# Cumulated sums of a gated attention layer: from two fp32r matmuls on split parts to one fp32 matmul

## The chip, the core and the metric

The kernel runs on one core of a Trainium2 chip. Its metric is the device time of one execution in microseconds (us). TensorE (PE) multiplies matrices into PSUM; VectorE (DVE), ScalarE (ACT) and GpSimd (POOL) work elementwise; SyncE (SP) issues the DMAs. Each engine works off its own list of instructions in order, and semaphores set by hand hold the lists together. Three runs of the kernel before took 774.81, 778.25 and 778.7 us.

## The reference, cut to what matters

The reference is a block of three layers on `x` of 16 x 64 x 512: a quantised cross attention, a layer with cumulated sums and a gated feed-forward part, and a routed spline layer. The change lies in the middle layer:

```python
qkv = _rms(x) @ w_qkv.T
q, k, v = jnp.split(qkv, 3, axis=-1)
q = _rms(q)
k = _rms(k)
w = jnp.exp(k)
kv_cum = jnp.cumsum(w * v, axis=1)
w_cum = jnp.cumsum(w, axis=1)
y = jax.nn.sigmoid(q) * (kv_cum / (w_cum + 1e-06))
uv = y @ w_swiglu.T
u, g = jnp.split(uv, 2, axis=-1)
return x + u * jax.nn.silu(g) @ w_out.T
```

The sums run over the 64 positions of a sequence. Later in the block the signs of features choose one of 64 tiles per row, so rounding errors of `y` matter and the kernel works with nearly full fp32 throughout.

## The kernel before, in words

The 1024 rows are eight tiles (t = 0 to 7) of 128 rows, two sequences each. The kernel is three stages on the same engines: attention, cumulation (the middle layer up to `y`) and feed-forward with routing. In the trace the cumulation runs from about 370 us to 470 us.

A matmul that needs fp32 precision is written as three in fp32r, a type that one pass handles: each operand is split into a high part (a rounded copy) and a low part (the rest), and `split3` (L149 to L151) adds low x high, high x low and high x high. In the profile fp32r operands of a matmul are printed as f32, so fp32 and fp32r have to be told apart by their tiles. Tiles declared F32R are fp32r (`hT_h`, `hT_l`, `hid_h`, `hid_l`, `parts`, `yT_h`, `yT_l`, `tri_r`); `tri`, `ident`, `ones`, `xf`, `z`, `work` are plain fp32.

In the cumulation the tiles follow one another on all engines. One turn t of the loop is, on PE: `project(t,0)` and `project(t,1)` (k and q, 12 matmuls of 128 x 512 each), `cumulate(t-1)`, `turn(t+1)` (four transposes of the next normalised rows, L1282), `project(t,2)` (v), `turn_y(t-2)` (four transposes of `y`, L1267). A cumulated sum over rows is a matmul with a triangular matrix as the stationary operand. `cumulate(t)` makes two sums, of the weights `w_e` into bank `ps_w` and of the weighted values `wv` into bank `ps_wv`. Here the triangular matrix is exact in fp32r, so two parts suffice: L1257 takes the low part, L1258 the high part.

The parts are made on two engines. ACT computes `exp` of the same bank twice: L1377 in fp32 into `w_e`, L1380 rounded to fp32r into `sum_h[:,0]`. DVE's `weighted(t)` multiplies `wv` (L1229), subtracts for the low part of the weights (L1231), copies `wv` to fp32r (L1233) and subtracts for its low part (L1235). `sum_h` and `sum_l` are the buffers `hid_h` and `hid_l`, which the feed-forward stage uses later. There is one set of them, so L1380 waits until `cumulate` of the tile before is done.

After the sums, DVE makes the denominator (L1206, L1207), ACT its reciprocal by Ln and Exp (L1241, L1242), and DVE's `mixed` refines that and multiplies in the second sum (L1212, L1213, L1217), which gives `y(t)`. `cumulate(t)` waits for `y(t-1)`, since it overwrites `ps_w` and `ps_wv`. In DVE's list turn t is: `weighted(t-1)`, `y_low(t-3)` (L1221), `mixed(t-2)`, the norm's arguments for tile t (L1325), `hT_l` of tile t+1 (L1301), the root's Newton step (L106 to L109), `denominator(t-1)`. The turn t = 2 carries the last attention tile as well.

The last cumulation is in the next stage: PE runs `up(0)` (24 matmuls of the feed-forward), then `cumulate(7)`, `turn_y(6)`, `up(1)`, `turn_y(7)`, `up(2)`. The feed-forward weights are split too: ACT rounds a chunk (L1190, `chunk_high`), POOL subtracts (L1196, `chunk_low`), and `up(n)` waits for POOL's chunk n.

Of the kernel before, what the change touches and what calls it, by code (L numbers as in the profile page):

```python
# [14 lines left out]
F32R = mybir.dt.float32r  # L15
BF16 = mybir.dt.bfloat16
ALU = mybir.AluOpType
# [3 lines left out]
P = 128  # L21
# [4 lines left out]
T = B * N // P  # L26
# [15 lines left out]
def block_program(nc, a, out):  # L42
# [5 lines left out]
    def sb(s, name, shape, dt=F32):  # L48
        return s.enter_context(nc.sbuf_tensor(name, shape, dt))
# [4 lines left out]
    def sem(name):  # L54
        return ctx.enter_context(nc.semaphore(name))
# [115 lines left out]
    def f32(ap):  # L171
        return ap.bitcast(F32)
# [962 lines left out]
    y_sb = z[:, 4:6]  # L1135
    q_e = z[:, 6:8]
    w_e, wv, hn = (xf[:, i:i + 2] for i in range(0, 6, 2))
    tri_r = sb(pb, "tri_r", [P, P], F32R)

    hid_h = sb(pb, "hid_h", [P, 2, HALF], F32R)  # L1140
    hid_l = sb(pb, "hid_l", [P, 2, HALF], F32R)
    sum_h, sum_l = hid_h, hid_l
    yT_h = sb(pb, "yT_h", [P, KC, B * N], F32R)
    yT_l = sb(pb, "yT_l", [P, KC, B * N], F32R)
    pp = scope()
# [13 lines left out]
    s_rk = sem("s_rk")  # L1159
    s_we = sem("s_we")  # L1160
    s_wv = sem("s_wv")
    s_tri = sem("s_tri")
    s_wh = sem("s_wh")
    s_wvh = sem("s_wvh")
    s_sl = sem("s_sl")
    s_cum = sem("s_cum")
    s_den = sem("s_den")
    s_rec = sem("s_rec")
# [30 lines left out]
    def bank(t, n):  # L1199
        return ps_qkv[(3 * t + n) % 4]  # L1200
# [23 lines left out]
    def weighted(t):  # L1224
        nc.vector.wait_ge(s_we, 2 * t + 1)
        nc.vector.wait_ge(s_qkv, 3 * t + 3)
        if t >= 1:
            nc.vector.wait_ge(s_cum, 2 * t)
        nc.vector.tensor_tensor(wv[:, t % 2], bank(t, 2)[:], w_e[:, t % 2], ALU.mult).then_inc(s_wv, 1)  # L1229
        nc.vector.wait_ge(s_wh, t + 1)  # L1230
        nc.vector.tensor_tensor(sum_l[:, 0], w_e[:, t % 2], f32(sum_h[:, 0]), ALU.subtract).then_inc(s_sl, 1)  # L1231
        nc.vector.wait_ge(s_wv, t + 1)
        nc.vector.tensor_copy(sum_h[:, 1], wv[:, t % 2]).then_inc(s_wvh, 1)  # L1233
        nc.vector.wait_ge(s_wvh, t + 1)
        nc.vector.tensor_tensor(sum_l[:, 1], wv[:, t % 2], f32(sum_h[:, 1]), ALU.subtract).then_inc(s_sl, 1)  # L1235

    def reciprocal(t):
        nc.scalar.wait_ge(s_den, t + 1)
# [9 lines left out]

    def cumulate(t):

        if t == 0:
            nc.tensor.wait_ge(s_tri, 1)
        if t >= 1:
            nc.tensor.wait_ge(s_y, t)
        for i, bank_i in enumerate((ps_w, ps_wv)):
            nc.tensor.wait_ge(s_sl, 2 * t + i + 1)
            nc.tensor.matmul(bank_i[:], tri_r[:], sum_l[:, i], start=True, stop=False)  # L1257
            nc.tensor.matmul(bank_i[:], tri_r[:], sum_h[:, i], start=False, stop=True).then_inc(s_cum, 1)  # L1258

    def turn_y(t):  # L1260
        nc.tensor.wait_ge(s_y, t + 1)
# [36 lines left out]
    def cumulation_vector(v):  # L1298
        def turned(t):
            v.wait_ge(s_thi, t + 1)  # L1300
            v.tensor_tensor(hT_l[:, t % 2].rearrange("p c n -> p (c n)"), ps_t[:],  # L1301
                            f32(hT_h[:, t % 2]).rearrange("p c n -> p (c n)"), ALU.subtract).then_inc(s_tlo, 1)

        v.tensor_copy(tri_r[:], tri[:]).then_inc(s_tri, 1)
        turned(0)
        outputs_scale(T - 1)
        for t in range(T):

            if t >= 1:
                weighted(t - 1)  # L1310
            if t >= 3:
                y_low(t - 3)
            if t >= 2:
                mixed(t - 2)
            if t == 3:
                norm_roots(LATE)
            if t == 0:
                for go in outputs_steps():
                    go()
                outputs_codes(T - 1)  # L1320
            if t == 2:
                outputs_turned(T - 1, ps_y)

            v.wait_ge(s_sq, 2 * t + 2)
            dve.link(v.tensor_scalar(mse[:, t], ms[:, t], 1.0 / D, RMS_EPS, ALU.mult, ALU.add))  # L1325
            v.engine_nop().then_inc(s_ln, 1)
            if t + 1 < T:
                turned(t + 1)
            root_vector(rq[:, t], mse[:, t], rq0[:, t], rq1[:, t])
            dve.link(v.tensor_scalar(nrq[:, t:t + 1], rq[:, t, 1:2], -1.0, None, ALU.mult))  # L1330
            v.engine_nop().then_inc(s_rk, 1)
            if t >= 1:
                denominator(t - 1)
            if t == 2:
                outputs_projected(T - 1, ps_y)
                residual(T - 1)
                v.wait_ge(s_x1, T)
                row_stats(T - 1)
                norm_args(LATE, RMS_EPS)

    def cumulation_scalar(act):
        def turned(t):
            act.wait_ge(s_t, t + 1)
            if t >= 2:
                act.wait_ge(s_qkv, 3 * t - 3)
            nc.scalar.activation(hT_h[:, t % 2].rearrange("p c n -> p (c n)"), ps_t[:], ACT.Copy).then_inc(s_thi, 1)

        def square(t, i):
            act.wait_ge(s_qkv, 3 * t + i + 1)
            if t == 0 and i == 0:  # L1350
                act.wait_ge(s_xb, T)
            if t >= 1:
                act.wait_ge(s_sq, 2 * t - 1 + i)
            nc.scalar.activation(junk[:, i], bank(t, i)[:], ACT.Square, accum_out=ms[:, t, i:i + 1]).then_inc(s_sq, 1)

        turned(0)
        for t in range(T):
            if t >= 3:
                y_high(t - 3)
            if t >= 2:  # L1360
                reciprocal(t - 2)
            square(t, 0)
            if t == 3:
                norm_estimates(LATE)
            if t + 2 < T:
                norm(t + 2)
            if t == T - 1:
                chunk_high(0)
            square(t, 1)
            root_scalar(mse[:, t], rq0[:, t])  # L1370
            if t + 1 < T:
                turned(t + 1)
            act.wait_ge(s_rk, t + 1)
            if t >= 2:
                act.wait_ge(s_cum, 2 * t - 2)
                act.wait_ge(s_den, t - 1)
            nc.scalar.activation(w_e[:, t % 2], bank(t, 0)[:], ACT.Exp, scale=rq[:, t, 0:1]).then_inc(s_we, 1)  # L1377
            if t >= 1:
                act.wait_ge(s_cum, 2 * t)
            nc.scalar.activation(sum_h[:, 0], bank(t, 0)[:], ACT.Exp, scale=rq[:, t, 0:1]).then_inc(s_wh, 1)  # L1380
            nc.scalar.activation(q_e[:, t % 2], bank(t, 1)[:], ACT.Exp, scale=nrq[:, t:t + 1]).then_inc(s_we, 1)

    def cumulation_tensor(pe):
        def project(t, n):
            pe.wait_ge(s_tlo, t + 1)

            m = 3 * t + n - 4
            if m >= 0:
                tm, nm = m // 3, m % 3
                if nm == 0:  # L1390
                    pe.wait_ge(s_wh, tm + 1)
                elif nm == 1:
                    pe.wait_ge(s_we, 2 * tm + 2)
                else:
                    pe.wait_ge(s_wv, tm + 1)
            for c in range(KC):
                if t == 0 and n == 0:
                    pe.wait_ge(s_qwl, c + 1)
                ins = split3(bank(t, n)[:], hT_h[:, t % 2, c], hT_l[:, t % 2, c], qw_h[:, c, n], qw_l[:, c, n],
                             c == 0, c == KC - 1)  # L1400
            ins.then_inc(s_qkv, 1)

        for t in range(T):
            project(t, 0)
            project(t, 1)
            if t >= 1:
                cumulate(t - 1)
            if t + 1 < T:
                turn(t + 1)

            if t == 1:
                turn_outputs(T - 1, ps_y)
            project(t, 2)
            if t == 2:
                project_outputs(T - 1, ps_y)
            if t >= 2:
                turn_y(t - 2)
# [403 lines left out]
    def feed_forward_tensor(pe):  # L1821
        def up(n):
            half = n // FC
            pe.wait_ge(s_fl, n + 1)
            tok = slice(half * HALF, (half + 1) * HALF)
            for tgt, off, done, free in ((ps_g, KC * P, s_g, s_gate), (ps_u, 0, s_u, s_hid)):
                if n == 0:
                    pe.wait_ge(s_wv, T - 1)
                    pe.wait_ge(s_we, 2 * T if off == 0 else 2)
                if n == 1:  # L1830
                    pe.wait_ge(s_wh, T)
                    pe.wait_ge(s_wv, T)
                if n >= 2:
                    pe.wait_ge(free, n - 1)
                for k in range(KC):
                    w = slice(off + k * P, off + (k + 1) * P)
                    ins = split3(tgt[n % 2][:], f_h[:, n % NR, w], f_l[:, n % NR, w],
                                 yT_h[:, k, tok], yT_l[:, k, tok], k == 0, k == KC - 1)
                ins.then_inc(done, 1)
# [190 lines left out]
```

## Time and profile before

| what | value |
|---|---|
| median of three runs | 778.25 us |
| time of the profiled execution | 777.9 us |
| its span, first to last instruction | 776.1 us |
| mean granted TensorE clock | 0.958 |
| PE busy | 692.0 us (89%) |
| DVE busy | 502.0 us (65%) |
| ACT busy | 370.1 us (48%) |
| POOL busy | 316.8 us (41%) |
| share of PE in the chain that ended last | 73% |

The profiled execution lies 1.8 us above its span and 0.35 us below the median. The chain that ended last is the work found by going back from the last instruction, at each step to what released it; an instruction off that chain does not set the end. A busy matmul row overlaps its neighbours, because matmuls are pipelined: what one of them costs is the distance between the starts of two that follow each other, not its duration.

### The profile page before, as it was taken

The numbers are of one execution on the slowest core, as the hardware profiler recorded it, in microseconds if no ns is written. First come the engines' busy times: TensorE is split into PE (matmuls) and PEld (weight loads), VectorE is DVE, ScalarE is ACT, GpSimd is POOL, SyncE is SP. The second block draws the span as 40 slices with busy tenths as digits, with TensorE's granted clock in tenths as the row PEclk, the third lists the DMA queues.
The fourth block names the chain that finished last, engine by engine and source line by source line (L and its number), as shares of the span: only waits on it lengthen the run. The fifth ranks groups of instructions, "written<-read, shape, count | busy, mean of one in ns | idle before, by whom it ended". The sixth has DMA issues, their size and how long they took to land.

```text
span 776.1 us, 12198 instructions
## 1 busy us (share of the span) xinstructions
PE 692.0 (89%) x4618; PEld 561.9 (72%) x4618; DVE 502.0 (65%) x873; ACT 370.1 (48%) x828; POOL 316.8 (41%) x224
## 2 busy tenths in 40 slices
PE   0479999999999999996899998999999999999860
PEld 0468887888888888885677776888888788888640
DVE  6977878555555564458677785344433698666688
ACT  4366766666666666657355564222222323222244
POOL 5542797656565652101000034534434254435000
PEclk9989998999999999998899999999999999999955
DMA  9020000400000000000300023232232223210002
GB/s 347 27 109 28 30 29 27 191 28 29 28 29 28 29 29 2 1 2 7 157 0 1 1 70 126 87 117 82 85 119 82 82 81 117 88 41 1 1 0 109
DMA packets 11226, 47.46 MB, mean 61 GB/s; under 512 B 1888, under 2 KB 2208, under 8 KB 10656
## 3 DMA queue, kind: packets, MB, share of 16 engines
q1 hardware_dynamic: 11168, 46.68, 17.2%
q8 instruction: 37, 0.61, 0.3%
q14 instruction: 21, 0.17, 0.1%
HBM read 44.58 MB, written 2.10 MB: 60 GB/s over the span
## 4 chain that ended last, share of the span: by engine, by line
PE 73%; DVE 14%; ACT 9%; issue 3%; POOL 1%; DMA 0%; ACTq 0%; DVEq 0%
PE ps_qkv L149 10%; PE ps_qkv L150 10%; PE ps_qkv L151 10%; PE ps_kv L149 4%; PE ps_kv L150 4%; PE ps_kv L151 4%; PE ps_o L637 4%; PE ps_s L585 3%; PE ps_pt L149 3%; PE ps_pt L150 2%; PE ps_pt L151 2%; PE ps_kv L622 2%; PE ps_pt L622 2%; ACT q_f L726 2%; ACT qd L736 1%
## 5 line engine op out<-in xcount | busy, mean ns | idle before, releaser
L1196 POOL TENSOR_TENSOR parts<-raw,parts 128x1536 fp32r<-128x1536 f32 (+1 forms) x38 | 116.7, 3077 | 164.8 <-ACT parts L1190 164.8
L149 PE MATMUL ps_qkv<-yT_h,parts 128*128 128x512 f32 x256 | 101.7, 397 | 3.7 <-POOL parts L1196 3.4
L151 PE MATMUL ps_qkv<-yT_h,parts 128*128 128x512 f32 x256 | 101.3, 396 | 0.0
L150 PE MATMUL ps_qkv<-yT_l,parts 128*128 128x512 f32 x256 | 101.3, 396 | 0.0
L1658 ACT ACTIVATE xf<-ps_qkv 128x512 f32<-128x512 f32 x32 | 19.1, 596 | 148.8 <-PE ps_qkv L151 148.8
L149 PE MATMUL ps_kv<-parts 128*128 128x256 f32 (+1 forms) x256 | 89.8, 351 | 0.0
L150 PE MATMUL ps_kv<-parts 128*128 128x256 f32 (+1 forms) x256 | 87.4, 341 | 0.0
L151 PE MATMUL ps_kv<-parts 128*128 128x256 f32 (+1 forms) x256 | 87.0, 340 | 0.0
L1712 DVE TENSOR_TENSOR z<-ps_qkv,xf 128x512 f32<-128x512 f32 x32 | 22.1, 692 | 98.1 <-PE ps_qkv L151 95.6
L994 DVE TENSOR_REDUCE nmax<-ps_s 128x4 f32<-128x1024 f32 x31 | 38.0, 1224 | 62.1 <-PE ps_s L585 61.6
L476 POOL TENSOR_TENSOR parts<-c_raw,parts 128x1024 fp32r<-128x1024 f32 x16 | 38.6, 2413 | 88.7 <-ACT parts L709 88.5
L807 ACT ACTIVATE probs<-ps_s,nmax 128x256 f32<-128x256 f32 x124 | 57.6, 476 | 5.4 <-DVE nmax L994 5.4
L149 PEld LDWEIGHTS ps_qkv<-yT_h,parts 128*128 128x128 f32 x256 | 48.1, 188 | 16.1 <-POOL parts L1196 4.6
L151 PEld LDWEIGHTS ps_qkv<-yT_h,parts 128*128 128x128 f32 x256 | 48.1, 188 | 11.6
L150 PEld LDWEIGHTS ps_qkv<-yT_l,parts 128*128 128x128 f32 x256 | 48.1, 188 | 11.5
L1716 DVE CAST hid_h<-z 128x512 fp32r<-128x512 f32 x32 | 52.3, 1635 | 3.2 <-PE ps_y L151 2.1
L151 PEld LDWEIGHTS ps_kv<-parts 128*128 128x128 f32 x256 | 49.4, 193 | 5.5
L149 PEld LDWEIGHTS ps_kv<-parts 128*128 128x128 f32 x256 | 49.8, 194 | 4.3
L150 PEld LDWEIGHTS ps_kv<-parts 128*128 128x128 f32 x256 | 49.7, 194 | 3.5
L1190 ACT ACTIVATE parts<-raw 128x1536 fp32r<-128x1536 f32 x32 | 47.3, 1479 | 5.1 <-PE ps_y L151 5.1
L814 ACT ACTIVATE pT<-ps_pt 128x512 f32<-128x512 f32 x32 | 19.1, 596 | 60.7 <-PE ps_pt L622 60.7
L149 PE MATMUL ps_qkv<-parts,hT_l 128*128 128x512 f32 x96 | 39.5, 411 | 6.1 <-DVE hT_l L1301 6.1
(382 smaller groups left out, 1708.6 us busy)
## 6 DMA issues: line engine op xcount, KB each, us to landing
raw<-in_wffn SPq DMA_DIRECT2D x32, 768.0 KB, 4.3
c_raw<-in_ctxT SPq DMA_DIRECT2D x16, 512.0 KB, 3.4
raw<-in_wqkvT SPq DMA_DIRECT2D x1, 3072.0 KB, 11.8
raw<-in_wkvT SPq DMA_DIRECT2D x4, 512.0 KB, 8.2
out<-raw SPq DMA_DIRECT2D x8, 256.0 KB, 2.1
x_sb<-in_x SPq DMA_DIRECT2D x1, 1536.0 KB, 12.2
raw<-in_wq SPq DMA_DIRECT2D x1, 1024.0 KB, 6.5
raw<-in_wp SPq DMA_DIRECT2D x1, 1024.0 KB, 4.7
```

The costliest lines, as they stand in the source:

```text
L149: nc.tensor.matmul(out_ap, ll, rh, start=start, stop=False)
L150: nc.tensor.matmul(out_ap, lh, rl, start=False, stop=False)
L151: return nc.tensor.matmul(out_ap, lh, rh, start=False, stop=stop)
L476: pool.tensor_tensor(c_l[:, b % 2], c_raw[:, b % 2], f32(c_h[:, b % 2]), ALU.subtract).then_inc(s_csplit, 1)
L585: ins = pe.matmul(banks[:, i], qd[r, b % 2, g, i], k_sb[r, b % 2, g], start=True, stop=True)
L622: ins = pe.transpose(dst[:, at:at + P], probs[:, v % 3, i, c * P:(c + 1) * P], ident[:])
L637: ins = pe.matmul(ps_o[b % 2][r, w], pT[:, v % 3, c, q], v_sb[:, b % 2, c, w], start=(c == 0), stop=(c == 1))
L807: nc.scalar.activation(probs[:, v % 3, i], score_banks(v)[:, i], ACT.Exp, bias=nmax[:, v // 2 % 2, v % 2, i:i + 1], accum_out=sums[:, v // ...
L994: v.tensor_reduce(nmax[:, p % 2], pair_banks(p), X, ALU.max, negate=True).then_inc(s_max, 1)
L1190: nc.scalar.activation(f_h[:, n % NR], f_raw[:, n % NR], ACT.Copy).then_inc(s_fh, 1)
L1196: ins = nc.gpsimd.tensor_tensor(f_l[:, n % NR, w], f_raw[:, n % NR, w], f32(f_h[:, n % NR, w]), ALU.subtract)
L1716: v.tensor_copy(hid_high(n), hid).then_inc(s_hidh, 1)
```

## The change

The sums are made from `w_e` and `wv` themselves, in fp32, with the fp32 matrix `tri` as stationary operand, one matmul for each. With that the rounded exp on ACT (L1380), three instructions per tile on DVE (L1231, L1233, L1235), the fp32r copy of the triangular matrix (L1304) and the semaphores between them go. Waits for the rounded weights become waits for `w_e`.

```diff
     def weighted(t):
...
         nc.vector.tensor_tensor(wv[:, t % 2], bank(t, 2)[:], w_e[:, t % 2], ALU.mult).then_inc(s_wv, 1)
-        nc.vector.wait_ge(s_wh, t + 1)
-        nc.vector.tensor_tensor(sum_l[:, 0], w_e[:, t % 2], f32(sum_h[:, 0]), ALU.subtract).then_inc(s_sl, 1)
-        nc.vector.wait_ge(s_wv, t + 1)
-        nc.vector.tensor_copy(sum_h[:, 1], wv[:, t % 2]).then_inc(s_wvh, 1)
-        nc.vector.wait_ge(s_wvh, t + 1)
-        nc.vector.tensor_tensor(sum_l[:, 1], wv[:, t % 2], f32(sum_h[:, 1]), ALU.subtract).then_inc(s_sl, 1)
...
     def cumulate(t):
 
-        if t == 0:
-            nc.tensor.wait_ge(s_tri, 1)
         if t >= 1:
             nc.tensor.wait_ge(s_y, t)
-        for i, bank_i in enumerate((ps_w, ps_wv)):
-            nc.tensor.wait_ge(s_sl, 2 * t + i + 1)
-            nc.tensor.matmul(bank_i[:], tri_r[:], sum_l[:, i], start=True, stop=False)
-            nc.tensor.matmul(bank_i[:], tri_r[:], sum_h[:, i], start=False, stop=True).then_inc(s_cum, 1)
+        nc.tensor.wait_ge(s_we, 2 * t + 1)
+        nc.tensor.matmul(ps_w[:], tri[:], w_e[:, t % 2], start=True, stop=True).then_inc(s_cum, 1)
+        nc.tensor.wait_ge(s_wv, t + 1)
+        nc.tensor.matmul(ps_wv[:], tri[:], wv[:, t % 2], start=True, stop=True).then_inc(s_cum, 1)
...
-        v.tensor_copy(tri_r[:], tri[:]).then_inc(s_tri, 1)
         turned(0)
...
             nc.scalar.activation(w_e[:, t % 2], bank(t, 0)[:], ACT.Exp, scale=rq[:, t, 0:1]).then_inc(s_we, 1)
-            if t >= 1:
-                act.wait_ge(s_cum, 2 * t)
-            nc.scalar.activation(sum_h[:, 0], bank(t, 0)[:], ACT.Exp, scale=rq[:, t, 0:1]).then_inc(s_wh, 1)
             nc.scalar.activation(q_e[:, t % 2], bank(t, 1)[:], ACT.Exp, scale=nrq[:, t:t + 1]).then_inc(s_we, 1)
...
                 if nm == 0:
-                    pe.wait_ge(s_wh, tm + 1)
+                    pe.wait_ge(s_we, 2 * tm + 1)
```

On VectorE, in turn t = 3 of the cumulation, the list behind the product `wv` (L1229, now L1223) stands as follows before (-) and now (+); `z` holds the denominators, the reciprocal and `y`, and the last row of each part is `y(1)`.

```order
-L1231 TENSOR_TENSOR hid_l<-xf,hid_h 128x512
-L1233 CAST hid_h<-xf 128x512
-L1235 TENSOR_TENSOR hid_l<-xf,hid_h 128x512
-L1221 TENSOR_TENSOR yT_l<-ps_y,yT_h 128x4x128
-L1212 TENSOR_TENSOR z<-z 128x512
-L1213 SCALAR_TENSOR_TENSOR z<-z 128x512
-L1217 SCALAR_TENSOR_TENSOR z<-ps_wv,z 128x512
+L1215 TENSOR_TENSOR yT_l<-ps_y,yT_h 128x4x128
+L1206 TENSOR_TENSOR z<-z 128x512
+L1207 SCALAR_TENSOR_TENSOR z<-z 128x512
+L1211 SCALAR_TENSOR_TENSOR z<-ps_wv,z 128x512
```

`y(1)` now stands four instructions behind the product instead of seven, and `y_low` (L1221, now L1215) follows the product directly.

On TensorE, `cumulate(1)` in turn t = 2, between two projections:

```order
 L151 MATMUL ps_qkv<-parts,hT_h 128x512
-L1257 MATMUL ps_w<-hid_l,tri_r 128x512
-L1258 MATMUL ps_w<-hid_h,tri_r 128x512
-L1257 MATMUL ps_wv<-hid_l,tri_r 128x512
-L1258 MATMUL ps_wv<-hid_h,tri_r 128x512
-L1282 MATMUL ps_t<-ident,xf 128x128 x4
+L1242 MATMUL ps_w<-xf,tri 128x512
+L1244 MATMUL ps_wv<-xf,tri 128x512
+L1268 MATMUL ps_t<-ident,xf 128x128 x4
```

Four instructions in fp32r became two in fp32, at the same place of the list.

## Rows read from the trace of the kernel before

**Rows 1.** Stretches: length, busy time and instructions of PE, PEld, DVE, ACT, POOL, clock.
```profile
core 0: us, PE busy (x) PEld busy (x) DVE busy (x) ACT busy (x) POOL busy (x), PEclk, DMA share, GB/s
390.00:400.00 10.00, 10.00 (x47) 8.20 (x47) 7.50 (x17) 6.13 (x14) 0.77 (x1) 1.00 0.00 0
...
420.00:430.00 10.00, 9.99 (x48) 7.95 (x47) 7.42 (x18) 6.23 (x15) 1.09 (x1) 1.00 0.00 0
...
460.00:470.00 10.00, 7.73 (x35) 5.78 (x34) 7.65 (x12) 6.76 (x8) 4.74 (x3) 1.00 0.13 42
```

**Rows 2.** Timeline of PE in turn t = 4: start, duration, line, tiles, shape.
```profile
416.25 0.40 PE L150 MATMUL ps_qkv<-parts,hT_h 128*128 128x512 f32 x1
...
421.29 0.40 PE L151 MATMUL ps_qkv<-parts,hT_h 128*128 128x512 f32 x1
421.70 0.50 PE L1257 MATMUL ps_w<-hid_l,tri_r 128*128 128x512 f32 x1
422.03 0.39 PE L1258 MATMUL ps_w<-hid_h,tri_r 128*128 128x512 f32 x1
```

**Rows 3.** Timeline of DVE in turn t = 5.
```profile
426.99 0.68 DVE L1229 TENSOR_TENSOR xf<-ps_qkv,xf 128x512 f32<-128x512 f32 x1
427.59 0.68 DVE L1231 TENSOR_TENSOR hid_l<-xf,hid_h 128x512 fp32r<-128x512 f32 x1
...
429.26 0.68 DVE L1221 TENSOR_TENSOR yT_l<-ps_y,yT_h 128x512 fp32r<-128x512 f32 x1
429.86 0.68 DVE L1212 TENSOR_TENSOR z<-z 128x512 f32<-128x512 f32 x1
...
431.30 0.69 DVE L1217 SCALAR_TENSOR_TENSOR z<-ps_wv,z 128x512 f32<-128x512 f32 x1
```

**Rows 4.** Timeline of PE ahead of cumulate(2), cumulate(7) and up(2); last, idle time and its releaser.
```profile
409.72 0.39 PE L151 MATMUL ps_qkv<-parts,hT_h 128*128 128x512 f32 x1
411.35 0.50 PE L1257 MATMUL ps_w<-hid_l,tri_r 128*128 128x512 f32 x1 [1.24 <-DVE z L1217]
411.69 0.39 PE L1258 MATMUL ps_w<-hid_h,tri_r 128*128 128x512 f32 x1
...
462.30 0.40 PE L151 MATMUL ps_qkv<-yT_h,parts 128*128 128x512 f32 x1
463.23 0.50 PE L1257 MATMUL ps_w<-hid_l,tri_r 128*128 128x512 f32 x1 [0.54 <-DVE z L1217]
463.57 0.40 PE L1258 MATMUL ps_w<-hid_h,tri_r 128*128 128x512 f32 x1
...
474.56 0.50 PE L149 MATMUL ps_qkv<-yT_h,parts 128*128 128x512 f32 x1 [1.67 <-POOL parts L1196]
```

**Rows 5.** Timeline of DVE at the stage's start.
```profile
370.96 0.23 DVE L1304 CAST tri_r<-tri 128x128 fp32r<-128x128 f32 x1
371.22 0.69 DVE L1301 TENSOR_TENSOR hT_l<-ps_t,hT_h 128x512 fp32r<-128x512 f32 x1
```

**Rows 6.** Timeline of PE, plain fp32 matmuls of 128 columns.
```profile
79.54 1.05 PE L523 MATMUL ps_m<-work,ones 128*128 128x128 f32 x8
```

**Rows 7.** Groups of PE's instructions by form: busy us, mean ns, idle before.
```profile
L523 PE MATMUL ps_m<-work,ones 128*128 128x128 f32 x16 | 2.1, 274 | 0.0
```

**Rows 8.** Line L585, plain fp32 of 256 columns: shortest, median, longest ns.
```profile
L585 PE MATMUL ps_s<-k_sb,qd x248: 376/376/789, 50.8 to 349.2; 64*128 64x256 f32 x124
```

**Rows 9.** Timeline of ACT in turns t = 4 and 5.
```profile
426.22 0.68 ACT L1380 ACTIVATE hid_h<-ps_qkv,rq 128x512 fp32r<-128x512 f32 x1
426.79 0.69 ACT L1381 ACTIVATE z<-ps_qkv,nrq 128x512 f32<-128x512 f32 x1
...
428.52 0.63 ACT L1242 ACTIVATE z<-z 128x512 f32<-128x512 f32 x1
```

**Rows 10.** Chain that ended last: start, duration, engine, tile, line.
```profile
421.70 0.50 PE ps_w L1257
...
432.04 0.50 PE ps_w L1257
```

More of the change, by code:

```diff
@@ L1137, in block_program @@
     w_e, wv, hn = (xf[:, i:i + 2] for i in range(0, 6, 2))
-    tri_r = sb(pb, "tri_r", [P, P], F32R)
     hid_h = sb(pb, "hid_h", [P, 2, HALF], F32R)
     hid_l = sb(pb, "hid_l", [P, 2, HALF], F32R)
-    sum_h, sum_l = hid_h, hid_l
     yT_h = sb(pb, "yT_h", [P, KC, B * N], F32R)
@@ L1161, in block_program @@
     s_wv = sem("s_wv")
[L1162 to L1165, printed above, removed]
     s_cum = sem("s_cum")
@@ L1830, in up @@
                 if n == 1:
-                    pe.wait_ge(s_wh, T)
+                    pe.wait_ge(s_we, 2 * T - 1)
                     pe.wait_ge(s_wv, T)
```

## The prediction

> **What bounds the kernel now.** I read the page first, then the stretches of the cumulation, then the timelines of PE, DVE and ACT there. The page gives PE 73% of the chain that ended last; the question is whether that also holds in the stage that the change touches. It does: in the middle of the cumulation PE is busy 10.0 of 10 us, DVE only 7.4 to 7.5 and ACT 6.1 to 6.2 [rows 1]. So an instruction that leaves DVE or ACT gives nothing by itself; it gives something only where PE stands still for it, and time added to PE counts in full. Only the end of the stage, with PE at 7.7 of 10, has larger holes.
>
> PE's step per fp32r matmul of 512 columns is (421.29 - 416.25) / 22 = 0.229 us, over 23 matmuls in a row [rows 2]. Against it the places where PE waits can be read off:
> - cumulate(3): the last projection matmul starts at 421.29, so L1257 could start at 421.52. Its successor L1258 starts at 422.03, as if L1257 had started at 421.80. PE loses 0.28 us [rows 2]. The cause is y(2) on DVE, which cumulate waits for; in the next turn the same instruction, L1217, ends at 431.30 + 0.69 = 431.99, a little before cumulate(4) [rows 3]. The same loss stands in cumulate(3) to cumulate(6): 4 x 0.28 = 1.12 us.
> - cumulate(2): could start at 409.95, runs as if from 411.46; 1.51 us lost to y(1) [rows 4].
> - cumulate(7): could start at 462.53, runs as if from 463.34; 0.81 us lost to y(6) [rows 4].
> - The first projection waits for hT_l, and right ahead of that DVE casts the triangular matrix: 371.22 - 370.96 = 0.26 us [rows 5].
>
> Together PE loses 1.12 + 1.51 + 0.81 + 0.26 = 3.70 us to work that the change takes away or shortens. That is all it can win; cumulate(0) and cumulate(1) stand in stretches where PE never stops [rows 1].
>
> **What it adds.** Before, a tile's two sums are four fp32r matmuls: 4 x 0.229 = 0.92 us. How an fp32 matmul of 128 x 512 runs, the trace does not show, but smaller ones do. L523 issues four matmuls in a row and leaves eight records, so each fp32 matmul that is no transpose is two records. The eight take 1.05 us, the last of them 0.274: a step of (1.05 - 0.274) / 7 = 0.111 us for 128 columns [rows 6, 7]. Four times the columns is 0.443 us for a record, 0.887 for a matmul, 1.77 for a pair, 0.86 us more than now. As a check, L585's records take 376 ns for 256 columns against 274 for 128: 102 ns per 128 columns, so 0.41 per record and 1.63 a pair, 0.72 us more [rows 7, 8]. Bounds: at least nothing (each record as fast as an fp32r matmul, 4 x 0.229), at most 0.86 plus a weight load that no longer hides. I take 0.86, from the spacing of records that follow each other as these will. Eight tiles: 8 x 0.86 = 6.88 us, all on the engine that bounds.
>
> The Trainium skill (FP8 and Floating Point Precision, TensorE Precision Notes) says that a true fp32 product takes four passes through the array, high and low part of each operand with each other. This speaks against the change, because the split that it replaces needs only two. The trace shows two records where the page counts four passes, each at nearly double the step, so the two agree in kind. By the page a pair would be eight steps of 0.229 = 1.83 us, 0.92 more than now, and the sum 8 x 0.92 - 3.70 = +3.7 us; by the rows it is the one below.
>
> **Do the waits really go?** DVE's three removed instructions take from 427.59 to 429.26, 1.67 us per tile [rows 3]; the rounded exp that leaves ACT is 426.79 - 426.22 = 0.57 us [rows 9]. In the steady turns y is then held by ACT's reciprocal: L1242 ended at 429.15 and now ends 0.57 earlier, at 428.58. From there L1212, L1213, L1217 need what they need now, 431.99 - 429.86 = 2.13 us, so y ends at 430.71 instead of 431.99, 1.28 us earlier. PE wants it 0.28 us earlier at least, so 1.0 us is to spare. The step per turn, now 432.04 - 421.70 = 10.34 us [rows 10], becomes PE's own work and grows by 0.86 - 0.28 = 0.58 us.
>
> In turn 2 DVE runs without a pause from hT_l(3) to y(1). This stretch starts when PE has done cumulate(0) and cumulate(1) and the transposes behind them, 2 x 0.86 - 0.26 = 1.46 us later than now; y(1) loses 1.67, so it ends 0.2 us earlier than now, at 411.1, while PE comes to cumulate(2) at 409.95 + 1.46 = 411.41. The wait is gone, with 0.3 us to spare. PE's lengthening and the wait cancel up to here.
>
> At the end, cumulate(7): PE comes 1.46 - 1.51 + 0.86 + 4 x 0.58 = 3.13 us later, at 465.66. y(6) hangs on y_low(5) and so on ACT, which has lost only the 0.57; its start hangs on project(7,1), 2.55 us later than now. y(6) comes some 2.0 to 2.3 us later than its 463.2, at 465.2 to 465.5: just in time. If that is misjudged it costs up to 0.3 us.
>
> Behind it everything moves along: turn_y(6) releases ACT, ACT then does the reciprocal, the gate and the chunk, POOL its low part, and up(2) waits for POOL at 474.56 [rows 4]. That chain starts from PE, so POOL's wait covers nothing. After up(2) the feed-forward is the same as before. The waits that move from the rounded weights to w_e come earlier than they did, and PE stops at none of them.
>
> **Sum.** +6.88 - 3.70 = +3.2 us. Against the profiled execution's 777.9 this is 781.1; the median of the runs lies 0.35 above that execution, so 781 to 781.5. I say 781.2, +0.4%. With 0.72 for 0.86 it is +2.1, with the page's count +3.7; with 0.3 to 0.5 us of misjudged slack the likeliest case spans +1.8 to +4.5, 779.7 to 782.4 on a clean measurement.
>
> **Rivals.**
> - The waits stay (slower). If y does not come earlier, because the reciprocal on ACT or the denominator moves back with the longer sum into ps_w, only the cast's 0.26 is won: 6.88 - 0.26 = +6.6 us, 784.5. The place is cumulate(2) to cumulate(7), and it decides when y is delayed by more than 1.0 us in the steady turns. Against it: the denominator stands behind hT_l in DVE's list and so behind the next tile's transposes, which PE runs only after both sums. For it: the slack in turn 2 and at the end is only 0.2 to 0.3 us. Half of it would be +4.9.
> - Weight loads stick out (slower). Each of the four records loads its weights again, 0.19 us; 8 x 4 x 0.19 = 6.1 us on top, +9.3, 787. Against it: L523's records follow at 0.111 us although each has its own load [rows 6].
> - The records run as fast as fp32r ones (no change to slightly faster): -3.7 us, 774.4. Against it stands the same row: 128 columns of fp32 cost 0.111, nearly half of what 512 of fp32r cost.
> - DVE's and ACT's relief is worth more than the PE holes that I count, as in turn 2, where DVE is the bound (faster). Turn 2 could gain at most 1.67 instead of 1.51, so this alone can't turn the sign; it needs the cheap records as well.
>
> **How the numbers follow.** About 0.5%, or 3.9 us, is what a measurement of this kernel can tell from no change. The forecast has 0.72, and about a fifth of that lies above +3.9, mostly by the page's price and the scatter of runs (those of before lie 3.9 us apart). Waits that stay in part or whole: 0.13, all slower. Weight loads: 0.04. Cheap records: 0.06, half of it past -3.9 with scatter. Something else: 0.05, split evenly. Slower 0.14 + 0.13 + 0.04 + 0.02 = 0.33; faster 0.03 + 0.02 = 0.05; within 0.5% the rest, 0.62. The range goes from 777.5 (the check's price and a low run) to 784.5 (all waits stay).
>
> **What would show it.** The sums appear as two records each, starts 0.43 to 0.45 us apart, cumulate taking 1.7 to 1.8 us up to the transposes. PE has no idle time by L1217 ahead of any cumulate but perhaps the second and the last. The step from one cumulate to the next in turns 3 to 7 is 10.9 us instead of 10.34. up(2) starts about 3 us later than 474.56 and the time behind it is as long as before. A record well under 0.4 us, or a turn under 10.6 us, would make the prediction wrong on the side of gain; idle time in the steady turns, on the side of loss.

## The result and the profile after

The changed kernel takes 780.15 us (median of 11 runs, 779.24 to 784.0) against 776.33 us (median of 11) for the kernel before beside it: ratio 1.0054, 95% interval 1.0037 to 1.0070. The first run below times it again on one chip with other kernels: 1.0047 (1.0030 to 1.0063). That is 3.6 to 4.2 us of 776. Both intervals lie above 1, so the kernel became slower, by about the 0.5% that the prediction set as the limit to "no change".

The profiled execution of the changed kernel is the slowest of its 11 runs (784.0 us, span 781.8). It is read here for where time goes inside the stage; what the change costs is taken from the ratios.

A part of the loss lies outside the traced span. A run's time exceeds its span by 1.74 to 1.86 us in all runs with a span on record of the kernels that keep splitting instructions (the kernel before, e2, e6 to e11), and by 2.12 to 2.23 us in all runs of those without them (the changed kernel, e1, e3, e4, e5). These are some 0.4 us more; what causes them, no run shows.

The middle of the stage came out as forecast. These are the sums on PE, in the timeline and by form; a record's duration is 592 ns, and each line of the timeline holds both records of a matmul (x2). They answer [rows 2, 6 and 7]:

```profile
423.03 0.40 PE L151 MATMUL ps_qkv<-parts,hT_h 128*128 128x512 f32 x1
423.26 1.02 PE L1242 MATMUL ps_w<-xf,tri 128*128 128x512 f32 x2
424.12 1.02 PE L1244 MATMUL ps_wv<-xf,tri 128*128 128x512 f32 x2
424.98 0.60 PE L1268 MATMUL ps_t<-ident,xf 128*128 128x128 f32 x4
...
434.13 1.02 PE L1242 MATMUL ps_w<-xf,tri 128*128 128x512 f32 x2
```
```profile
L1242 PE MATMUL ps_w<-xf,tri 128*128 128x512 f32 x16 | 8.2, 592 | 0.0
```

A matmul takes 424.12 - 423.26 = 0.86 us, a record 0.43, the pair 424.98 - 423.26 = 1.72 us. L1242 starts 0.23 us behind the projection, with no wait in between. A turn is 434.13 - 423.26 = 10.87 us; before it was 10.34 [rows 10].

What PE waited for between 370 and 485 us, in the changed kernel: releaser, us in total, times, the longest:

```profile
PE ps_qkv L149 <- DVE hT_l L1287: 5.7, 1, 5.7
PE ps_qkv L149 <- POOL parts L1190: 3.7, 2, 3.3
PE ps_y L1253 <- DVE wp_t L398: 0.9, 1, 0.9
```

The waits for y [rows 4] are gone, all of them. But the wait for POOL ahead of up(2), 1.67 us before [rows 4], is 3.3 us. PE's timeline there:

```profile
466.36 1.02 PE L1242 MATMUL ps_w<-xf,tri 128*128 128x512 f32 x2
...
469.08 0.50 PE L149 MATMUL ps_qkv<-yT_h,parts 128*128 128x512 f32 x1 [0.41 <-POOL parts L1190]
...
474.78 0.60 PE L1253 MATMUL ps_y<-ident,z 128*128 128x128 f32 x4
478.68 0.50 PE L149 MATMUL ps_qkv<-yT_h,parts 128*128 128x512 f32 x1 [3.30 <-POOL parts L1190]
...
479.36 0.63 PE L151 MATMUL ps_qkv<-yT_h,parts 128*128 128x512 f32 x1
...
481.92 0.63 PE L151 MATMUL ps_qkv<-yT_h,parts 128*128 128x512 f32 x1
482.34 0.49 PE L149 MATMUL ps_qkv<-yT_h,parts 128*128 128x512 f32 x1
...
485.93 0.39 PE L149 MATMUL ps_t<-parts,hid_l 128*128 128x512 f32 x1
```

In the kernel before, up(1) and down(0) start here:

```profile
466.60 0.50 PE L149 MATMUL ps_qkv<-yT_h,parts 128*128 128x512 f32 x1 [1.73 <-POOL parts L1196]
...
480.27 0.39 PE L149 MATMUL ps_t<-parts,hid_l 128*128 128x512 f32 x1
```

After the gap the matmuls of up(2) last 0.63 us instead of 0.40 and follow each other at 0.43 instead of 0.23 us. The stretches show why: the granted clock (behind the busy times) is 0.50, that is 1.2 of 2.4 GHz.

```profile
core 0: us, PE busy (x) PEld busy (x) DVE busy (x) ACT busy (x) POOL busy (x), PEclk, DMA share, GB/s
...
476.00:478.00 2.00, 0.00 (x0) 0.00 (x0) 2.00 (x2) 1.87 (x3) 2.00 (x2) 1.00 0.74 291
478.00:480.00 2.00, 1.32 (x4) 1.07 (x5) 1.97 (x3) 0.00 (x0) 2.00 (x2) 0.78 0.17 40
480.00:482.00 2.00, 2.00 (x6) 1.52 (x6) 2.00 (x1) 0.00 (x0) 2.00 (x1) 0.50 0.92 344
482.00:484.00 2.00, 2.00 (x9) 1.64 (x8) 1.02 (x2) 0.60 (x1) 0.05 (x1) 0.87 0.59 98
```

In the kernel before, the stretch in which up(2) starts:

```profile
474.00:476.00 2.00, 1.44 (x6) 1.21 (x7) 1.93 (x4) 1.39 (x2) 1.04 (x2) 1.00 0.22 40
```

up(2) takes 485.93 - 478.68 = 7.25 us up to down(0); before it took 480.27 - 474.56 = 5.71. So this execution pays 1.54 us for the clock. The Trainium skill (TensorE: Matmul & The Clock Gate, Why this matters for your kernels) advises against long idle gaps between bursts of matmuls, since the clock halves behind them; the trace agrees, with 0.50 behind the gap of 3.30 us and 1.00 behind the 1.67 us before.

Why the gap grew is in the chain that ended last (start, duration, piece):

```profile
466.52 0.87 PE ps_w L1242 x2
...
467.41 0.70 DVE z L1200
...
468.14 1.45 DVE z L1201
...
469.61 0.64 ACT z L1229
...
472.82 1.38 ACT parts L1184
...
474.27 4.37 POOL parts L1190 x3
```

The same pieces of the kernel before:

```profile
464.00 0.70 DVE z L1206
...
464.73 0.70 DVE z L1207
...
465.45 0.64 ACT z L1241
...
470.11 4.41 POOL parts L1196 x3
```

up(2) needs chunk 2's low part, and that hangs on cumulate(7) through the denominator, the reciprocal, the gate and the chunk's rounding. From cumulate(7) to up(2) it took 478.68 - 466.36 = 12.32 us, before 474.56 - 463.34 = 11.22, so 1.10 more. Only the first of the two sums stands ahead of the denominator: it starts 467.41 - 466.36 = 1.05 us behind cumulate(7)'s start instead of 464.00 - 463.34 = 0.66, 0.39 more. From L1201's start to the reciprocal's it takes 469.61 - 468.14 = 1.47 us instead of 465.45 - 464.73 = 0.72, 0.75 more: L1201 takes 1.43 us where L1207 before took 0.69. POOL works on chunk 1 meanwhile. It did so before as well, but there POOL's chunk was the longer one, 4.75 us against 4.20 now; why DVE is the one that is held here, no run shows. The rest of the chain is 0.04 us shorter.

up(1) in front of the gap needs only chunk 1, which does not hang on cumulate(7): it moved by 469.08 - 466.60 = 2.48 us, up(2) by 478.68 - 474.56 = 4.12. The difference, 1.64 us, is the growth of the gap.

**How stages of two executions are compared below.** From down(0) on, every profiled execution here takes 295.7 to 295.9 us to its end. Ahead of the stage they differ, in no order that follows the kernel: the first projection starts between 368.6 and 372.6 us and finds TensorE at 1.2 GHz after a long wait; 7 to 14 matmuls then follow at 0.43 instead of 0.23 us. So I take the time from the first projection to down(0), less 0.2 us for each of those slow first steps. The kernel before: 480.27 - 371.97 - 8 x 0.2 = 106.7 us. The changed kernel: 485.93 - 372.57 - 9 x 0.2 = 111.6 us, +4.9, of which 1.5 are the clock's. These lengths are good to about 0.2 us.

### The profile page after: what moved, and what is told of

Same layout as the page of the kernel before. It is cut to its first block, busy times and chain, and to the rows that moved or that the text cites. A ratio compares the mean times of both kernels' runs of the same rounds, so it can differ in the third digit from the quotient of the medians.

```text
span 781.8 us, 12165 instructions
## 1 busy us (share of the span) xinstructions
PE 699.1 (89%) x4618; PEld 564.0 (72%) x4618; DVE 493.5 (63%) x848; ACT 365.9 (47%) x820; POOL 315.4 (40%) x224
## 4 chain that ended last, share of the span: by engine, by line
PE 75%; DVE 12%; ACT 8%; issue 3%; POOL 1%; DMA 1%; ACTq 0%; DVEq 0%
PE ps_qkv L149 10%; PE ps_qkv L151 10%; PE ps_qkv L150 10%; PE ps_kv L149 4%; PE ps_kv L150 4%; PE ps_kv L151 4%; PE ps_o L637 4%; PE ps_s L585 3%; PE ps_pt L149 3%; PE ps_pt L150 2%; PE ps_pt L151 2%; PE ps_kv L622 2%; PE ps_pt L622 2%; ACT q_f L726 2%; ACT qd L736 1%
## 5 line engine op out<-in xcount | busy, mean ns | idle before, releaser
L1698 DVE CAST hid_h<-z 128x512 fp32r<-128x512 f32 x32 | 55.9, 1745 | 3.2 <-PE ps_y L151 2.1
```

The lines of the kernel that those rows point to most:

```text
L1698: v.tensor_copy(hid_high(n), hid).then_inc(s_hidh, 1)
```

## The experiments

Each was timed against the kernel before on the same chip. "Stage" is the length defined above, from the one profiled execution.

| run | ratio, 95% interval | (ratio - 1) x 776 us | stage against before, us | slow steps in up(2) |
|---|---|---|---|---|
| changed kernel | 1.0054 (1.0037 to 1.0070) | +4.2 | +4.9 | yes |
| e1 changed, again | 1.0047 (1.0030 to 1.0063) | +3.6 | +4.8 | yes |
| e2 fp32 sums, splits kept | 1.0098 (1.0077 to 1.0119) | +7.6 | +8.4 | yes |
| e3 no splits, fp32r sums | 0.9968 (0.9954 to 0.9983) | -2.5 | -2.7 | no |
| e4 changed, chunk 2 early | 1.0013 (0.9998 to 1.0028) | +1.0 | +0.6 | no |
| e5 changed, gap filled | 1.0039 (1.0026 to 1.0052) | +3.0 | +3.3 | no |
| e6 weights alone in fp32 | 1.0044 (1.0026 to 1.0062) | +3.4 | +3.1 | yes |
| e7 before, chunk 2 early | 0.9977 (0.9962 to 0.9991) | -1.8 | -1.9 | no |
| e8 e7 and low part on POOL | 0.9966 (0.9952 to 0.9980) | -2.6 | -2.2 | no |
| e9 before, longer gap | 1.0016 (1.0000 to 1.0031) | +1.2 | +2.5 | yes |
| e10 before, sums behind v | 0.9970 (0.9953 to 0.9986) | -2.3 | -2.4 | no |
| e11 e10 and chunk 2 early | 0.9951 (0.9935 to 0.9968) | -3.8 | -4.3 | no |

**e1, the changed kernel again.** No edit.

> The changed kernel once more, beside the next three on one chip. Theory A (longer sums on PE, 8 x 0.80 = 6.4 us, less 3.7 us of waits for y that went): +2.7 us in every run, and the rest of the +4.2 measured so far comes from runs in which TensorE falls to 1.2 GHz in the 3.3 us gap ahead of up(2), about 1.5 us each: mean clock 0.955 in those runs, 0.959 or more in the others, and times apart by 1.5 to 2 us. Rival B (the slower clock is chance at other places): times do not sort by mean clock.

In this profiled execution up(2) starts with the steps of 2.4 GHz and falls to those of 1.2 GHz 1.3 us later, for eight matmuls:

```profile
476.39 0.50 PE L149 MATMUL ps_qkv<-yT_h,parts 128*128 128x512 f32 x1 [3.31 <-POOL parts L1190]
...
477.20 0.40 PE L149 MATMUL ps_qkv<-yT_h,parts 128*128 128x512 f32 x1
...
477.69 0.63 PE L151 MATMUL ps_qkv<-yT_h,parts 128*128 128x512 f32 x1
```

So the place is the one that A names. In the eleven runs of the result, times had followed the mean clock: 780.65 to 784.0 us at 0.955, 779.24 to 781.15 at 0.959 and above. Here the sorting failed: this execution has the highest mean (0.962) and the longest time (781.69) of its six, the lowest (0.957) the shortest (778.85). A core's mean clock cannot tell the fall of this one gap from others. Whether every execution pays for it is not told by that number.

**e2, fp32 sums with all the splitting work kept,** and **e3, no splitting work with sums that cost PE what they did.** Together with the two kernels these are the four corners of the change.

```diff
-            nc.tensor.matmul(bank_i[:], tri_r[:], sum_l[:, i], start=True, stop=False)
-            nc.tensor.matmul(bank_i[:], tri_r[:], sum_h[:, i], start=False, stop=True).then_inc(s_cum, 1)
+            nc.tensor.matmul(bank_i[:], tri[:], (w_e, wv)[i][:, t % 2], start=True, stop=True).then_inc(s_cum, 1)
```

> The kernel before, but PE makes both sums as one fp32 matmul each of the fp32 weights and weighted values; ACT's second exp and DVE's three instructions for the parts still run, their results are not used, and cumulate still waits for them. Theory A: y is as late against the turn as before, so the waits stay and the whole 6.4 us shows: +6.4 us against the kernel before, ratio 1.0082, 10.34 + 0.80 = 11.14 us per turn. Rival C (DVE and ACT had slack, their relief is worth nothing, the waits shrink as PE gets longer): the same as the changed kernel, +2.7 to +4.2.

```diff
-        nc.tensor.matmul(ps_w[:], tri[:], w_e[:, t % 2], start=True, stop=True).then_inc(s_cum, 1)
+        nc.tensor.matmul(ps_w[:], tri_r[:], hid_h[:, t % 2], start=True, stop=False)
+        nc.tensor.matmul(ps_w[:], tri_r[:], hid_h[:, t % 2], start=False, stop=True).then_inc(s_cum, 1)
```

(against the changed kernel; `wv` likewise in `hid_l`)

> The other half alone: weights and weighted values are written once, in fp32r, and each sum is two fp32r matmuls of the same rounded operand, so PE does as much as before and DVE and ACT as little as after; the low parts are left out of the sums and the rounded operand is counted twice, in numerator and denominator alike. The cast of the triangular matrix stays. Theory A: the waits ahead of cumulate(2) to cumulate(7) go, 1.12 + 1.51 + 0.81 = 3.4 us: -3.4 us, ratio 0.9956, 10.06 us per turn. Rival C: no change.

The chain of e2, two cumulations apart by one turn, and what PE waits for:

```profile
433.23 1.12 PE ps_w L1257 x2
...
444.37 1.12 PE ps_w L1257 x2
...
466.27 0.87 PE ps_w L1257 x2
```
```profile
PE ps_w L1257 <- DVE z L1217: 1.2, 1, 1.2
```

A turn of 11.14 us, as A said, and the wait ahead of cumulate(2) unchanged at 1.2. The first two records take 1.12 us instead of 0.86: the 0.27 us of the steady wait are still there. So in cumulate(2) to cumulate(6) longer sums do not use up the waits. They push y back with themselves, since y's chain begins behind the sums. cumulate(7) is the exception: its two records take 0.87 us, right behind up(0), and the 0.81 us of its wait are gone although the splits are kept. The total is 1.2 us above the expectation all the same. L1207 takes 1.48 us here, as L1201 does in the changed kernel, and behind a gap of 3.3 us up(2) takes 8.29 instead of 5.71 us, with thirteen steps at 1.2 GHz.

The chain of e3, and its wait:

```profile
417.47 0.24 PE ps_w L1247
...
427.54 0.23 PE ps_w L1247
```
```profile
PE ps_w L1246 <- DVE z L1213: 0.5, 1, 0.5
```

A turn of 10.07 us, as A said, so the relief is worth the 0.28 us per turn and the wait of cumulate(2). At cumulate(7) the wait stays, with 0.50 us of idle time against 0.54 before [rows 4]: PE comes there earlier than in the changed kernel. So the 0.81 us counted for it are not won, and that is why it is -2.5 and not -3.4. C falls: DVE's and ACT's relief is worth 2.5 us by itself, and without it the longer sums cost 7.6. Added, the two halves make +5.1; the changed kernel measures 3.6 to 4.2. It also saves the cast, 0.26 us by the prediction's row, which makes 4.8. In the traces up(2) pays 1.0 us more for the clock in e2 than in the changed kernel, 2.58 against 1.54; whether that is the rest is not shown, and the intervals of e2 and e3 reach 1.6 and 1.1 us to either side.

**e4, the changed kernel with chunk 2 rounded early,** and **e7, the same edit on the kernel before.**

```diff
         chunk_high(1)
+        chunk_high(2)
         y_high(T - 2)
...
-            if n + 2 < STEPS:
+            if 1 <= n < STEPS - 2:
                 chunk_high(n + 2)
```

> The changed kernel with ACT's rounding of feed-forward chunk 2 moved from behind the first gate to directly behind chunk 1, where ACT waits 3.96 us for turn_y(6). Theory A: POOL makes chunk 2's low part right behind chunk 1's, by 473.5, and up(2) starts behind turn_y(7) without a wait: 3.3 us less than the changed kernel, and 0.5 to 1.5 us more since the clock no longer falls there; within 0.1% of the kernel before. Rival D (the wait for POOL only moves on to down(0) or up(3), since POOL and DVE get in each other's way): at most 1 us gained on the changed kernel.

> The kernel before with chunk 2 rounded early, as in the fourth run. Theory A: up(2) starts behind turn_y(7) without its 1.67 us wait: -1.7 us, ratio 0.9978. Rival D: up(2)'s wait moves on, no change.

In e4's waits POOL is down from 3.7 to 0.4 us, with a new small one for `y_low` ahead of turn_y(7):

```profile
PE ps_y L1253 <- DVE yT_l L1215: 0.8, 1, 0.8
PE ps_qkv L149 <- POOL parts L1190: 0.4, 1, 0.4
```

e4 gains 2.6 us on e1 by the ratios (1.0047 to 1.0013), e7 gains 1.8 on the kernel before, so D falls: the wait does not move on. The changed kernel gains more from the same edit, because it had lost more at this place. What is left of its loss is 1.0 us, with an interval that reaches zero. e4's expected gain was 3.8 to 4.8 us. By the stages of the two profiled executions it is 4.2, the clock's 1.5 among them; by the ratios it is only 2.6, which is less than expected. So the times show the gap's growth, but not whether the clock's price is paid in full.

Between e7 and e4, both without a long gap ahead of up(2) and each against the kernel before on its chip, the change itself can be read: +1.8 + 1.0 = 2.8 us by the ratios, 2.5 by the stages. The prediction's sum with the measured price is 6.4 - 3.7 = 2.7.

**e5, the gap filled.**

```diff
+    FILL = 12
...
         turn_y(T - 1)
+        pe.wait_ge(s_gate, 1)
+        for _ in range(FILL):
+            pe.matmul(ps_g[0][:], f_h[:, 1, 0:P], yT_h[:, 0, 0:HALF], start=True, stop=True)
         up(2)
```

> The changed kernel with twelve matmuls of 128 x 512 in fp32r put between turn_y(7) and up(2), into a bank that up(2) overwrites; they take 2.75 us of the 3.3 us in which PE waits for POOL and delay nothing. Theory A (the 3.3 us gap lets TensorE's clock fall to 1.2 GHz, which costs up(2) 1.5 us): the clock stays at 2.4 GHz there, 1.5 us less than the changed kernel, ratio to the kernel before 1.0028. Rival B (the fall belongs to the profiled executions or to chance, the rest of the loss is elsewhere): no change, 1.0047.

```profile
472.37 3.04 PE L1853 MATMUL ps_qkv<-yT_h,parts 128*128 128x512 f32 x12
475.97 0.50 PE L149 MATMUL ps_qkv<-yT_h,parts 128*128 128x512 f32 x1 [0.56 <-POOL parts L1190]
...
476.54 0.40 PE L151 MATMUL ps_qkv<-yT_h,parts 128*128 128x512 f32 x1
```

Within the stage up(2) starts as late as in the changed kernel, and keeps steps of 0.23 us; the stage is 1.6 us shorter than the changed kernel's. The ratio falls to 1.0039, the value that A gives being 1.0028 and B's 1.0047, and its interval holds both. So the fall is tied to the idle gap in the trace. That it costs the full 1.5 us in executions without a profile is not settled.

**e9, the kernel before with a longer gap.** Two copies on ACT ahead of chunk 2:

```diff
+            if n == 0:
+                nc.scalar.wait_ge(s_f[2], 16)
+                nc.scalar.activation(hid_h2[:].rearrange("p a n -> p (a n)"), f_raw[:, 2, 0:2 * HALF], ACT.Copy)
+                nc.scalar.activation(hid_l2[:, 0], f_raw[:, 2, 0:HALF], ACT.Copy)
             if n + 2 < STEPS:
                 chunk_high(n + 2)
```

> The kernel before with 1.6 us of copying put on ACT ahead of chunk 2's rounding, into a buffer that nothing uses until the end, so that PE waits 3.3 us instead of 1.67 ahead of up(2), as in the changed kernel. Theory A: TensorE's clock falls in this gap too: 1.6 + 1.5 = +3.1 us, ratio 1.0040, and the first seven to nine matmuls of up(2) at steps of 0.43 us. Rival B (the fall comes from the fp32 matmuls, not from the gap): +1.6 us, ratio 1.0021, and steps of 0.23 us.

```profile
473.19 0.50 PE L149 MATMUL ps_qkv<-yT_h,parts 128*128 128x512 f32 x1 [2.47 <-POOL parts L1196]
...
473.83 0.63 PE L151 MATMUL ps_qkv<-yT_h,parts 128*128 128x512 f32 x1
```

The gap became only 2.47 us, mostly since POOL needed 3.74 us instead of 4.40 for the chunk; the clock fell all the same, in a kernel whose sums are fp32r. So B falls in the trace: the gap does it, not the fp32 sums. The time, +1.2 us, is below A's sum even for this gap (0.8 longer and 1.5 for the clock, 2.3), but its interval, 0 to 2.4 us, holds both that and the gap alone. Whether every execution pays for the clock is not told here either.

**e6, the weights alone in fp32.** `weighted` loses L1231, ACT loses L1380, and `cumulate` becomes:

```diff
+        nc.tensor.wait_ge(s_we, 2 * t + 1)
+        nc.tensor.matmul(ps_w[:], tri[:], w_e[:, t % 2], start=True, stop=True).then_inc(s_cum, 1)
+        nc.tensor.wait_ge(s_sl, t + 1)
+        nc.tensor.matmul(ps_wv[:], tri_r[:], sum_l[:, 1], start=True, stop=False)
+        nc.tensor.matmul(ps_wv[:], tri_r[:], sum_h[:, 1], start=False, stop=True).then_inc(s_cum, 1)
```

> Half the change: the sum of the weights is one fp32 matmul, the sum of the weighted values keeps its two fp32r parts. ACT's second exp and one DVE subtraction per tile go, 0.57 and 0.60 us. Theory A: PE +0.40 us per tile, 3.2 us; the steady waits go wholly, 1.12, that of cumulate(2) by about 0.8, that of cumulate(7) by about 0.5: +0.8 us, ratio 1.001, and a turn of 10.34 + 0.40 - 0.28 = 10.46 us. Rival (cost and relief both halve): half of the changed kernel's loss, +1.8 us, ratio 1.0024, a turn of 10.6 us.

```profile
419.82 0.86 PE ps_w L1254 x2
...
430.28 0.86 PE ps_w L1254 x2
```

The turn is 10.46 us, A's number to the hundredth; the total misses it (+3.4 instead of +0.8). Up to cumulate(7), whose first record, counted back from L1257 at 462.76, stands as if from 461.67, this kernel is (461.67 - 368.76 - 13 x 0.2) - (463.34 - 371.97 - 8 x 0.2) = 0.5 us behind the kernel before; A's terms give 7 x 0.40 - 2.42 = 0.4. The rest arises behind cumulate(7), as in the changed kernel: L1207, the denominator's second instruction, meets POOL and takes 1.47 us, the gap ahead of up(2) is 3.3 us, and the clock falls.

```profile
463.45 1.47 DVE L1207 SCALAR_TENSOR_TENSOR z<-z 128x512 f32<-128x512 f32 x1
```

**e8, the low part of the weights on POOL,** on top of e7: L1231 leaves `weighted`, and POOL does it:

```diff
+    def weights_low(t):
+        nc.gpsimd.wait_ge(s_we, 2 * t + 1)
+        nc.gpsimd.wait_ge(s_wh, t + 1)
+        nc.gpsimd.tensor_tensor(sum_l[:, 0], w_e[:, t % 2], f32(sum_h[:, 0]), ALU.subtract).then_inc(s_slw, 1)
```

> As the seventh run, and the low part of the weights (L1231) is made by POOL, which is idle in the cumulation, instead of DVE. PE does what it does in the kernel before. Theory A: y comes 0.6 us earlier, the steady waits go (1.12 us), that of cumulate(2) shrinks by 0.6: -1.7 on top of the seventh run, -3.4 in all, ratio 0.9956, a turn of 10.06 us. Rival (DVE and POOL share the way to SBUF, and what POOL does stretches DVE's instructions on z by up to 0.7 us): nothing on top of the seventh run.

```profile
425.17 1.30 POOL L1292 TENSOR_TENSOR hid_l<-xf,hid_h 128x512 fp32r<-128x512 f32 x1 [5.48 <-ACT hid_h L1388]
```
```profile
425.84 0.93 DVE L1232 CAST hid_h<-xf 128x512 fp32r<-128x512 f32 x1
```

The ratio is 0.9966 against 0.9977 for e7, within each other's intervals, and the turn stays 10.37 us (one is 10.61): the rival. Of A's terms only cumulate(2)'s wait shows, 0.70 us of idle time instead of 1.25 in e7. While POOL runs (425.17 to 426.47) DVE's copy takes 0.93 instead of 0.42 us, which gives back most of the 0.60 us that left DVE.

**e10 and e11, the sums later in the turn.** If PE's loss is a wait that comes too early in its list, the splits can stay and the order can change. e11 adds e7's edit.

```diff
             project(t, 1)
-            if t >= 1:
-                cumulate(t - 1)
             if t + 1 < T:
                 turn(t + 1)
...
             project(t, 2)
+            if t >= 1:
+                cumulate(t - 1)
```

> The kernel before, fp32r parts and all, with cumulate(t-1) moved on PE from behind project(t,1) to behind project(t,2), 3.2 us later in the turn. Theory A: y is there before PE asks for it, so the waits ahead of cumulate(2) to cumulate(6) go as they did in the changed kernel, without its longer sums: -1.12 - 1.0 = -2.1 us or more, ratio 0.9973, a turn of 10.06 us. Rival (the denominator and the second exp, which wait for the sums, move back by as much and y with them): no change, a turn of 10.34 us.

> The tenth run with chunk 2 rounded early as in the seventh. If both theories hold they add: -2.1 - 1.8 = -3.9 us or more, ratio 0.995; if the tenth run gains nothing, as the seventh, 0.9977.

```profile
422.70 0.23 PE ps_w L1258
...
432.77 0.23 PE ps_w L1258
```

A turn of 10.07 us and -2.3 us (e10); with chunk 2 early -3.8 us (e11), 0.9951. Both expectations held. The waits of the steady turns and of cumulate(2) are gone without any arithmetic changed; cumulate(7), which stands in the next stage, keeps 0.8 us.

## Why the prediction was right or wrong

Forecast were 781.2 us, 777.5 to 784.5, from a sum of +3.2 us. The kernel takes 780.15, inside the range, but two errors of opposite sign meet in that number, and that is luck: the runs of the kernel before came out at 776.3 and not at the 778.25 that I counted from, and the sum itself is 0.4 to 1.0 us short. The ratio lies about on the border between "within 0.5%" (0.62) and "slower" (0.33): 1.0054 beyond it, 1.0047 within.

- **The record's price**: forecast 0.443 us from L523's spacing, measured 0.43. Right, a little high: 8 x (1.72 - 0.92) = 6.4 us instead of 6.88. The estimate by the Trainium skill's count of four passes (FP8 and Floating Point Precision, TensorE Precision Notes), each at the step of an fp32r matmul, was 1.83 for a pair; the trace has 1.72, and the rows of small fp32 matmuls, at 1.77 and 1.63, were nearer.
- **The steady waits go**: right. The turn is 10.87 us, forecast 10.92; e2 and e3 show that it is the relief of DVE and ACT that takes them away.
- **The cast**: its 0.26 us lie ahead of the first projection, outside the stage lengths, and no run isolates them.
- **cumulate(2)**: right; the 1.24 us wait is not in the list any more.
- **cumulate(7)**: no wait is left, as forecast; L1242 starts 0.24 us behind up(0)'s last matmul. In e2 this wait goes with the splits kept, so here the longer sums were enough. Up to here the stage is 2.2 us longer than before, by (466.36 - 372.57 - 9 x 0.2) - (463.34 - 371.97 - 8 x 0.2), and my sum with the measured price gives 7 x 0.80 - 1.51 - 1.12 - 0.81 = 2.2.
- **Behind cumulate(7)**: the step that failed. I wrote that everything moves along and that the feed-forward behind up(2) is the same as before. But up(2) moved 1.10 us against cumulate(7), 0.39 for the first sum and 0.75 since L1201 took 1.43 us beside POOL. And a gap of 3.3 us instead of 1.67 brought TensorE to 1.2 GHz, which made up(2) 1.54 us longer in the profiled execution. I had counted up(2)'s wait only for what it covers, not for what the engine does during it and behind it. In the stage this makes +3.3 by these terms and +4.9 with the clock. With the 0.4 us outside the span, a term that the forecast did not have, and less the cast's 0.26, it is +3.4 and +5.0; the measured +3.6 to +4.2 lies between the two. e4 and e5 show the place. How often the clock's part is paid outside a profile stays open.
- **The rivals**: that the waits stay was the slower rival, and the slower side came nearer to true by another mechanism, which I had not listed. Weight loads did not stick out (0.43 a record).

## What to carry to other kernels

Before fewer instructions on a half-idle engine are traded for more time on the full one, count the bounding engine's holes one by one: here they were worth 2.5 to 3.7 us and the longer sums cost 6.4 to 7.6, the larger figure with what they did to the gap behind them. If the holes are waits for a late operand, moving the waiting work further back in the bounding engine's list may fill them for nothing (e10: 0.3% faster, with the arithmetic as it was). And a shift through a chain that two engines share is not rigid: look at which idle gaps of PE it lengthens, since the matmuls behind a longer gap may run at half the clock.

## What the runs showed of the hardware

- Behind gaps of 3.30 us (changed kernel) and 2.47 us (e9) TensorE ran at 1.2 GHz for eight or so matmuls, behind one of 3.30 us in e2 for thirteen; behind 1.67 and 1.73 us (kernel before) it did not, and twelve matmuls that compute nothing of use, which left 0.56 us of the gap, kept it at 2.4 GHz (e5). In e1 the fall came 1.3 us after work had begun again.
- A plain fp32 matmul of 512 columns is two records that start 0.43 us apart, 1.9 times an fp32r matmul's 0.229 each.
- Where DVE and POOL worked on fp32 in SBUF at the same time, one of both was often stretched: L1201 to 1.43 us where L1207 before took 0.69, L1207 in e6 to 1.47, the copy in e8 to 0.93 from 0.42, and POOL's chunk to 4.40 from the 3.74 of e9. Not every pair shows it: in e9 L1221 and L1716, which read one operand from PSUM, took 0.69 and 0.68 us beside POOL, and POOL's part took 1.27.
- A run's time exceeded its span by 1.74 to 1.86 us with splitting instructions in the kernel and by 2.12 to 2.23 without; the cause is open.
